# Six of eight layer-norm tiles of the second chunk beside the first chunk's first matmuls

### What does this kernel compute?

```python
def _layer(x, ...):                        # run for two layers, x is 2048 x 1024 on a core
    ...                                    # local attention, x = x + o @ wo
    h = shift_token(x)                     # second half of the columns from the token before
    mu = h.mean(-1, keepdims=True)
    var = h.var(-1, keepdims=True)
    h = (h - mu) / jnp.sqrt(var + 1e-05) * lg + lb
    h = h @ w1 + b1
    a, g = jnp.split(h, 2, axis=-1)
    h = a * jax.nn.gelu(g, approximate=False)
    x = x + h @ w2 + b2
    return x
```

### What was edited?

Six of the eight tiles (8 to 13) get their statistics, root and normalized tile inside the loop over the hidden tiles, one tile every two hidden tiles; normalized tiles 8 to 11 are written there, 12 and 13 only have their statistics and root there. Tiles 14 and 15 have their statistics after the residual sums of token tiles 1 and 2. The turns of the first group of four tiles move from behind the second-matmul groups (3, 1) and (4, 0) to (0, 0) and (0, 1), those of the second group from (6, 1) and (7, 0) to (4, 1) and (5, 0). VectorE's evictions move with them.

```diff
@@ GpSimd
                 load_w1(l, 0, grp)
                 if grp < 10:
                     load_w2(l, 2 + 2 * grp, 4 + 2 * grp)
+                if 3 <= grp < 9:
+                    ln_root(l, grp + 5)
             load_w1(l, 1, 0)
             load_w1(l, 1, 1)
-            for i in range(8, NT):
-                ln_root(l, i)
+            ln_root(l, 14)
+            ln_root(l, 15)
@@ TensorE, ffn
-                    if tc == 0 and (ii, n) in ((3, 1), (4, 0)):
-                        turn_ln(2 * c + 2, 2 * (ii - 3))
-                        turn_ln(2 * c + 2, 2 * (ii - 3) + 1)
-                    if tc == 0 and (ii, n) in ((6, 1), (7, 0)):
-                        turn_ln(2 * c + 3, 2 * (ii - 6))
-                        turn_ln(2 * c + 3, 2 * (ii - 6) + 1)
+                    if tc == 0 and (ii, n) in ((0, 0), (0, 1)):
+                        turn_ln(2 * c + 2, 2 * n)
+                        turn_ln(2 * c + 2, 2 * n + 1)
+                    if tc == 0 and (ii, n) in ((4, 1), (5, 0)):
+                        turn_ln(2 * c + 3, 2 * (ii - 4))
+                        turn_ln(2 * c + 3, 2 * (ii - 4) + 1)
@@ ScalarE, ffn
+                if tc == 0 and ht in (5, 7, 9, 11):
+                    ln_tile(l, 8 + (ht - 5) // 2)
...
                 for G in (4 * l + 2, 4 * l + 3):
-                    for k in range(4):
-                        ln_tile(l, 4 * (G % 4) + k)
+                    if G % 4 == 3:
+                        for i in range(12, NT):
+                            ln_tile(l, i)
                     for f in (1, 3):
                         ln_out(l, G, f, TB[1], fP_T, 8 * l + 4 * (G % 2) + f + 1, fA_T)
@@ VectorE, ffn
+                if tc == 0 and ht % 2 == 0 and 2 <= ht < 14:
+                    statistics(7 + ht // 2)
...
-            if tc == 0:
-                for i in range(8, 12):
-                    statistics(i)
             for ii in range(8):
                 residual(ii)
-                if tc == 0 and ii == 3:
+                if tc == 0 and ii == 0:
                     ln_evict(l, 2 * c + 2, 0)
-                if tc == 0 and ii == 4:
                     ln_evict(l, 2 * c + 2, 2)
-                    for i in range(12, NT):
-                        statistics(i)
-                if tc == 0 and ii == 6:
-                    ln_evict(l, 2 * c + 3, 0)
-            if tc == 0:
-                ln_evict(l, 2 * c + 3, 2)
-            elif l:
+                if tc == 0 and ii in (1, 2):
+                    statistics(13 + ii)
+                if tc == 0 and ii in (4, 5):
+                    ln_evict(l, 2 * c + 3, 2 * (ii - 4))
+            if l and tc:
                 last_add(NT - 1)
```

More of the change, by code:

```diff
@@ L1419, in ffn, with statistics @@
             c, B = l * 2 + tc, FB[l]
+            def statistics(i):
+                ln_stats(l, i, 0)
+                ln_stats(l, i, 1)
             for ht in range(NHT):
@@ L1450, in residual @@
                             last_add(i - 1)
-            def statistics(i):
-                for n in range(2):
-                    ln_stats(l, i, n)
-            if tc == 0:
-                for i in range(8, 12):
-                    statistics(i)
             for ii in range(8):
                 residual(ii)
-                if tc == 0 and ii == 3:
+                if tc == 0 and ii == 0:
                     ln_evict(l, 2 * c + 2, 0)
-                if tc == 0 and ii == 4:
                     ln_evict(l, 2 * c + 2, 2)
-                    for i in range(12, NT):
-                        statistics(i)
-                if tc == 0 and ii == 6:
-                    ln_evict(l, 2 * c + 3, 0)
-            if tc == 0:
-                ln_evict(l, 2 * c + 3, 2)
-            elif l:
+                if tc == 0 and ii in (1, 2):
[3 more added lines that the diff above has]
+            if l and tc:
                 last_add(NT - 1)
```

### Where does the old version spend its time?

The page is one execution under the profiler, slowest core; times in us unless marked ns, Lnnn a source line. Parts: engine busy times, 40 slices in busy tenths (PEclk is TensorE's granted clock), DMA queues, the critical chain, the costliest instruction groups (busy, mean ns, idle before and its releaser), DMA issues.

```text
span 2239.0 us, 37866 instructions; the slowest of 8 cores (2223.4 to 2239.0 us)
## 1 busy us (share of the span) xinstructions
PE 2015.4 (90%) x14544; PEld 980.4 (44%) x14544; DVE 1019.6 (46%) x1859; ACT 846.8 (38%) x1323; POOL 862.0 (38%) x1019
## 2 busy tenths in 40 slices
PE   2799999998689998999779999889998999779998
PEld 1345555544345544444334444445554444334443
DVE  1355655554688885122122211688884222223333
ACT  1355655655456664211111111456664211112211
POOL 3555566665877772111000002777672110001101
PEclk8899999999899998999889999999998999889999
DMA  9500000005030000785004541030000674006722
GB/s 172 149 11 20 20 19 12 20 20 95 29 60 13 20 17 6 110 115 78 18 10 73 78 67 34 11 57 11 23 17 16 103 117 73 15 28 130 153 65 98
DMA packets 81051, 122.24 MB, mean 55 GB/s; under 512 B 5948, under 2 KB 55740, under 8 KB 80880
## 3 DMA queue, kind: packets, MB, share of 16 engines
q0 software_dynamic: 59440, 72.83, 21.8%
q1 hardware_dynamic: 21440, 46.99, 6.3%
HBM read 167.47 MB, written 16.78 MB: 82 GB/s over the span
## 4 chain that ended last, share of the span: by engine, by line
PE 64%; DVE 17%; POOL 7%; DMA 6%; issue 2%; ACT 2%; SPq 1%; POOLq 0%; DVEq 0%
PE pX L1017 7%; PE pJ L787 6%; PE pJ L927 4%; DVE cols L1300 4%; PE pJ L1017 4%; PE pJ L997 4%; PE pJ L998 3%; PE pS L997 3%; PE tbf L998 3%; PE pS L998 3%; PE pX L998 3%; PE pX L997 3%; PE tr L997 3%; DMA h2B<-x_sb 3%; POOL cols L520 2%
## 5 line engine op out<-in xcount | busy, mean ns | idle before, releaser
L502 POOL DMA_DIRECT2D w1bf<-w1p x44 | 40.0, 909 | 530.6 <-PE tbf L998 502.8
L1130 ACT ACTIVATE i_pt<-pX 128x768 bf16<-128x768 f32 (+2 forms) x232 | 159.2, 686 | 200.5 <-PE pX L881 188.3
L1300 DVE TENSOR_REDUCE cols<-pS 128x2 f32<-128x768 f32 (+2 forms) x232 | 184.1, 793 | 77.5 <-PE pS L855 72.3
L1017 PE MATMUL pX<-w2bf,geglu 128*128 128x512 bf16 x880 | 203.3, 385 | 0.0
L1427 DVE SCALAR_TENSOR_TENSOR geglu<-pX,b1a_sb,gelu 128x512 bf16<-128x512 f32 x88 | 62.0, 746 | 252.8 <-PE pX L998 252.8
L1249 DVE TENSOR_REDUCE cols<-pS 128x2 f32<-128x768 f32 (+2 forms) x128 | 115.1, 899 | 136.0 <-PE pS L721 123.1
L511 POOL TENSOR_SCALAR cols<-cols 128x1 f32<-128x1 f32 x96 | 18.3, 190 | 350.5 <-DVE cols L1352 174.1
L1194 ACT ACTIVATE gelu<-pS,b1g_sb 128x512 f32<-128x512 f32 (+1 forms) x88 | 55.7, 683 | 245.8 <-PE pS L998 245.8
L1017 PE MATMUL pJ<-w2bf,geglu 128*128 128x512 bf16 (+1 forms) x528 | 124.5, 390 | 26.8 <-DVE x_sb L1442 26.8
L1194 ACT ACTIVATE gelu<-pJ,b1g_sb 128x512 f32<-128x512 f32 x88 | 55.7, 684 | 235.5 <-PE pJ L998 235.5
L997 PE MATMUL pJ<-ln2T,w1bf 128*128 128x512 bf16 x352 | 136.3, 387 | 6.6 <-DVE ln2T L1395 4.3
(11 more groups left out here) (192 smaller groups left out, 4291.1 us busy)
## 6 DMA issues: line engine op xcount, KB each, us to landing
w1bf<-w1p POOLq DMA_DIRECT2D x40, 1024.0 KB, 9.9
w2bf<-w POOLq DMA_DIRECT2D x42, 256.0 KB, 10.9
x_scratch<-x_sb SPq DMA_DIRECT2D x16, 512.0 KB, 3.2
x1b<-x_scratch SPq DMA_DIRECT2D x16, 512.0 KB, 5.3
h2B<-x_sb SPq DMA_DIRECT2D x32, 254.0 KB
out<-x_sb SPq DMA_DIRECT2D x15, 512.0 KB, 2.9
i_wqkv<-wqkv POOLq DMA_DIRECT2D x2, 3072.0 KB, 25.4
x_sb<-x SPq DMA_DIRECT2D x1, 4096.0 KB, 18.7
```

Of the source, the lines that this page charges most:

```text
L1017: last = pe.matmul(ps[:, 0:512], B.gg[0:kw, (ii * NHT + kk) * 128:(ii * NHT + kk) * 128 + 128], B.w2[0:kw, kk * D + n * 512:kk * D + n * 5 ...
L1130: act.activation(bass.AP(IB[e // NT].pt[n % 3], 0, [[768, 128], [384, 2], [1, w]]), bass.AP(pX, 0, [[1024, 128], [512, 2], [1, w]]), AF.Ex ...
L1300: dve.tensor_reduce(i_mxp[e % 2][u % 2][:, u // 2 * 2:u // 2 * 2 + 2], bass.AP(pS, 0, [[1024, 128], [512, 2], [1, w]]), AX.X, ALU.max)._wa ...
```

### How fast was the old version?

| what | value |
|---|---|
| time, three runs | 2238.62, 2324.94, 2469.26 us (median 2324.94) |
| time of the profiled execution | 2240.54 us |
| its span, slowest core | 2239.0 us (cores 2223.4 to 2239.0) |
| TensorE busy | 2015.4 us, 90% |
| VectorE busy | 1019.6 us, 46% |
| ScalarE busy | 846.8 us, 38% |
| GpSimd busy | 862.0 us, 38% |
| mean granted TensorE clock of that core | 0.962 |

### Did it help?

The edit saved 1.0% of the run time.

The changed kernel takes 2214.26 to 2217.0 us and the kernel before 2238.11 and 2238.62 us; disturbed executions, longer at a lower clock, are left out here and below, and of the last experiment's trace only the part ahead of the disturbance is read. The ratio is 0.990 (95% interval 0.987 to 0.993): about 22 us are gained, a little over a third of the 60 that were forecast. The profiled execution took 2216.89 us with a span of 2215.3 us, against 2240.54 and 2239.0 us before.

What follows compares the result with a forecast made beforehand. TensorE was taken to bound the kernel where the change acts, with waits on the second chunk's layer norm. 54.5 + 7 + 2 - 4, about 60 us off 2239, gave 2182 us, range 2162 to 2222.

Steps and rivals of the forecast that it cites:

- four terms: Feed forward: 54.5 us of long waits, 7 of low clock, 2 at the second chunk's start, less 4 of new wait.
- TensorE's four long waits in the second matmuls: Second matmuls, both layers: 26.8 us for a residual sum and 27.7 for a normalized tile all vanish, 54.5 us.
- some 7 us of lower clock: After the long waits TensorE's matmuls run at a lower clock; some 7 us of this vanish too.
- Of the 4.3 us that TensorE waits at the start of the second chunk, about half stays: Second chunk's start: the last residual sum is still awaited, so 2 us of 4.3 are gained.
- A new wait of about 2 us in each layer: Third turn, behind the second group: needs a residual sum and a two-pass eviction first; 4 us lost in the sum.
- The statistics and the normalizing fit in idle time beside the first matmuls: First matmuls: VectorE busy 33.25 and ScalarE 31.73 of 165 us, so 5 us of statistics and as much normalizing fit.
- the wait of 17.31 us for a copy: Second matmuls of layer 0: VectorE sits 17.31 us waiting for a shifted half tile before its first residual sum.
- The strongest way to the other side: First matmuls: late shifted tiles stall VectorE's products, 5 us for each of eight tiles; 2220 us; chance of within 2% 0.29.

Runs made afterwards that it cites:

- the last experiment: From the changed kernel, the shifted copy of 127 rows is cut into 113 and 14 rows; 2205.44 to 2208.82 us, ratio 0.986.

### Why was the prediction right on one stage and wrong on the other?

The prediction summed four terms to a gain of about 60 us and forecast 2182 us; the kernel gained 22 and took 2214.3 to 2217.0 us, inside the stated range of 2162 to 2222 but near its slow end. The main cause of that outcome is the copies that shift a tile by one row. The change carries four of them in each layer, those of tiles 10 to 13, in among the weight loads of the feed forward's first matmuls (the loop over the hidden tiles). A copy of 127 rows occupies about one of the 16 DMA engines (alone it moves 25 GB/s at a DMA share of 0.07), and copies and weight loads hold each other up. The first matmuls grew by 22.8 and 17.6 us in the two layers, 40.4 us of the 63.3 that the second matmuls (those behind the hidden tiles) gave back. That this is the cause is shown by one edit: with each copy cut into 112 and 15 rows, and all else as changed, the first matmuls took 154.5 and 153.5 us, where the kernel before took 154.5, and the kernel took 2177.9 to 2181.8 us. With the cut at 113 and 14 rows instead it took 2205.4 to 2208.8 us. No view shows the engines one by one: that it is one engine is read from the share and from this pair of cuts. Once the copies were spread, the rest of the forecast sum came out.

Point by point:

- **TensorE's four long waits in the second matmuls, two for a residual sum and two for a normalized tile, vanish (54.5 us), and some 7 us of lower clock with them.** Right. The second matmuls of the first chunk went from 117.6 and 117.1 us to 85.7 in each layer, their granted clock from 0.88 and 0.87 to 1.00.
- **Of the 4.3 us that TensorE waits at the start of the second chunk, about half stays.** Right: 2.1 us.
- **A new wait of about 2 us in each layer, for the third turn of normalized tiles on TensorE.** Right: 3.7 us in both together. These four terms came to 60 us of gain in the second matmuls; 63.3 were measured.
- **The statistics and the normalizing fit in idle time beside the first matmuls.** This is the step that failed: the sum put the cost in the first matmuls at nothing, and it was 40.4 us. The busy time did fit, although the statistics were 8.6 us and not 5: VectorE went from 30.4 to some 39 us of a stretch of 154.5 and more. But busy time was the wrong measure. An engine's line is held by what it waits for, and the wait of 17.31 us for a copy, which the prediction had read in the second matmuls and counted as removed with the place, went along with the work. In its new place VectorE stood 11 to 17 us at each of the four copies of a layer, with the products that TensorE needs queued behind it.
- **The strongest way to the other side: copies land late, 5 us of waiting for each of eight tiles, 2220 us.** The kind of thing that happened was named, and not believed. That the size agrees (40.4 us against 40) is in part luck: TensorE waited 21.2 us for products, and the rest is 8.4 us of waits for weights, which this rival did not have, some 9 us of longer busy time, as the granted clock fell from 0.98 to 0.95 and 0.96, and a remainder of under 2 us. Its reason was half right. It blamed the DMA engines' share of 0.67, the bytes of the weights. With the second weights moved behind the copies, a third of the bytes beside them, products held TensorE no more, but the first weights still landed in 16.0 us and the kernel took 2200.9 to 2204.8 us. Those bytes are not what delays the first weights: they landed in 10.3 us, second weights and all, once the copies were cut into 112 and 15 rows.
- **What the prediction left out altogether** is the reverse effect, of copies on weights: beside the copies a load of the first weights landed in 15.8 us where 13.8 are in time. With the statistics moved later in line, so that VectorE waited for no copy, TensorE still waited 7.9 us for weights in each layer, and the kernel took 2200.8 to 2201.7 us. The two waits cover each other: in the changed kernel 21.2 us are put down to products and 8.4 to weights, and taking the first away in that run raised the second to 15.9.

The clue stood in the trace of the kernel before. Between 1076 and 1082 us a copy ran alone, at 25 GB/s and a DMA share of 0.07, about one sixteenth, while weight loads ran at about 200 GB/s and a share of 0.9 (length, busy time of TensorE, its weight loads, VectorE, ScalarE and GpSimd, granted clock, DMA share, GB/s):

```profile
1076.00:1082.00 6.00, 0.00 (x0) 0.00 (x0) 0.00 (x0) 0.00 (x0) 0.00 (x0) 0.50 0.07 25
```

The Trainium skill's page DMA: Bandwidth & Descriptors has the reason, in the section Why a DMA increments its semaphore by 16 and not by 1: the spread of a transfer over the engines is set by the divisors of its outermost size, and 127 has none up to 16 but one. The trace agrees, with its share of 0.07. That such a copy also slows the loads beside it is what the runs here add: 15.8 to 16.9 us instead of 10.3 to 11.4.

### What carries over to other kernels?

Before work is moved into a stretch with idle engines, move its waits along in thought: ask what it stands in line for there, what is behind it in that line, and which transfers meet in the new place. A transfer that shows a sixteenth of the DMA share (here 25 GB/s, where the weight loads ran at some 200) is to be suspected of sitting on one engine; cut its rows so that a multiple of 16 carries most of it, here 112 + 15 for 127, before its wait is hidden by other means. And when a wait is removed and the time moves little, look for the next wait that it had covered, as the waits for weights here.

### What was not expected of the hardware?

A wait can cost TensorE more than its length. In the changed kernel TensorE had run without a long pause since 959 us, waited 2.71 us for one of VectorE's products, and then ran at the lower of its two clock levels, 1.2 instead of 2.4 GHz (timeline of TensorE in layer 0; then two stretches, the last three numbers are granted clock, DMA share and GB/s):

```profile
984.51 0.59 PE L999 MATMUL pS<-ln2T,w1bf 128*128 128x512 bf16 x1 [2.71 <-DVE geglu L1437]
...
987.46 0.38 PE L1000 MATMUL pS<-ln2T,w1bf 128*128 128x512 bf16 x1
```
```profile
984.50:987.40 2.90, 2.89 (x7) 1.00 (x8) 2.01 (x3) 0.65 (x1) 0.00 (x0) 0.50 0.42 87
987.50:992.00 4.50, 4.50 (x23) 2.02 (x22) 0.00 (x0) 2.29 (x4) 0.00 (x0) 1.00 0.07 18
```

The seven matmuls from 984.51 to 987.46 us took 2.95 us where seven take 1.5 at 0.216 us each: 1.4 us on top of the 2.71. Not every wait does that: after the 3.25 us that end at 1003.17 us the matmuls go on at 0.216 us. Of the seven waits of over 2 us in the first matmuls of both layers, five (2.71, 3.98, 4.13, 6.22 and 6.63 us) were followed by 3 to 5.5 us at the lower level and two (2.36 and 3.25 us) were not; what decides it is not shown.

And SyncE's queue itself can be held. In the changed kernel the issue of the two-kilobyte row that completes the copy of tile 11 took 13.81 us, beside the weights and behind the copy of tile 10. At 1096.26 us, with only copies about, such an issue still took 9.76 us, so the weights alone are not the reason; with the copy cut into 112 and 15 rows it took 0.55 us.
